# A fused soft-MoE, state-space and soft-MoE kernel: the column subtraction one projection later, loads deferred, tokens turned ahead of the combine weights

### What is the reference?

```python
def _layernorm(x, eps=1e-05):
    return (x - mean(x)) / sqrt(var(x) + eps)

def _L0_ffn_ref(x, gamma_x, gamma_slot, slot_embeds, w1, w2):
    xn = rms_norm(x, gamma_x)
    se = rms_norm(slot_embeds, gamma_slot)
    logits = einsum('bsd,etd->bset', xn, se)            # 256 tokens x 512 slots
    dispatch = softmax(logits, axis=1)                   # over tokens
    slots = einsum('bsd,bset->betd', xn, dispatch)
    h = gelu(slots @ w1, approximate=False)
    processed = h @ w2
    combine = softmax(logits.reshape(b, s, e * t), axis=-1)   # over slots
    return einsum('bnd,bsn->bsd', processed.reshape(b, e * t, d), combine)

def _L0_attn_ref(x, ...):
    xz = (layernorm(x) * ln_g + ln_b) @ in_w.T + in_b
    x_proj, z = xz[..., :128], silu(xz[..., 128:])
    y = causal_convolution(x_proj, kernel(A_log, B_param, C_param, log_dt)) * z
    return clip(y @ out_w.T + out_b + x, -10.0, 10.0)

x = x + 0.5 * _L0_ffn_ref(_layernorm(x), ...)            # x is 32 x 256 x 128
x = x + _L0_attn_ref(_layernorm(x), ...)
x = x + 0.5 * _L0_ffn_ref(_layernorm(x), ...)
```

### What was edited?

TensorE: `less_colmax` goes behind the second of four projections, and in FFN1 the turning of the mixer's tokens goes ahead of it; in FFN2 the gated projection goes behind the first of the four hidden tiles instead of the second. VectorE: the variance of the next tokens (and in FFN2 their statistics) goes ahead of the first row maximum, the mixer's variance ahead of the subtraction `E_dl`, with one-column memsets after each wait; parts of the set-up change step. ScalarE: the copy `mT` goes ahead of the first exponentials, and some loads go to its queue. GpSimd: the set-up goes into earlier steps, and the response in eight parts instead of four. SyncE: tokens are turned ahead of the combine weights, and x chunks 1 to 7 are loaded after the first token transposes instead of ahead of them. The loop of FFN1 starts at step 11 instead of 7.

```diff
-        FFN1 = dict(first=-3, loop_from=7, loop_to=NB - 3, last=NB + 2)
+        FFN1 = dict(first=-3, loop_from=11, loop_to=NB - 3, last=NB + 2)
@@ SyncE
                 if 0 <= i + 1 < NB:
                     transpose_slots(base, i + 1)
-                    transpose_weights(base, i + 1)
                 if 0 <= i + 3 < NB:
                     transpose_tokens(base, i + 3)
+                if 0 <= i + 1 < NB:
+                    transpose_weights(base, i + 1)
...
-            for c in range(XCH):
+            def load_x(c):
                 sp.dma_start(x[:, c * XB * TT:(c + 1) * XB * TT, :],
                              x_dram[:, c * XB * TT:(c + 1) * XB * TT, :]).then_inc(x_in_s[c], 16)
...
+            load_x(0)
+            sp.dma_start(raw_w1[:, :], w1).then_inc(w_w1, 16)
...
             for n in range(-2, NB):
                 turns(0, n - 1)
-                if n == 8:
+                for c in {-2: (1, 2), -1: (3, 4), 0: (5, 6, 7)}.get(n, ()):
+                    load_x(c)
+                if n == RESP:
...
@@ GpSimd
                 if i_is(i, -3):
-                    decay()
-                if i_is(i, 0):
+                    pool.wait_ge(se_floor, 1)
+                    pool.tensor_tensor(sef[:, :], ms[:, :], mhalf[:, :], ALU.pow).then_inc(se_scale, 1)
+                if i_is(i, 1):
                     pool.wait_ge(n2_s, 1)
                     pool.tensor_tensor(nrm[:, :], n2[:, :], mhalf[:, 0:1], ALU.pow).then_inc(nrm_s, 1)
                 xn_parts(0, i, par, has)
-                if i_is(i, -2):
+                combine_parts(0, i, par, has)
+                if i_is(i, -3):
                     pool.wait_ge(b2_s, 1)
...
                     w1_parts()
-                combine_parts(0, i, par, has)
+                    decay()
+                if i_is(i, -2):
+                    gains()
                 if has(-1):
                     mixer_tokens(i, 1 - par, has)
-                if i_is(i, 1):
-                    gains()
-                if type(i) is int and 2 <= i < 6:
+                if type(i) is int and 2 <= i < 2 + PARTS:
                     response(i - 2)
@@ ScalarE
                 if has(2):
                     combine_weights(0, i, has)
-                    slot_weights(0, i, has)
                 if has(-2):
                     act.wait_ge(mT_ps, i - 1)
                     act.activation(mT[:, :], bankT[:, 0, :], ACT.Copy).then_inc(mT_s, 1)
                 if has(2):
+                    slot_weights(0, i, has)
                     exact_slot_weights()
@@ VectorE
                     stats(i + 3)
                     dve.wait_ge(bn_s, i + 4)
+                    dve.memset(pause[:, :], 0.0)
+                    variance(base, i, nxt)
...
                     dve.wait_ge(mixed, i + 4)
+                    dve.memset(pause[:, :], 0.0)
+                    stats(i + 3)
+                    dve.wait_ge(bn_s, i + (NB + 4))
+                    dve.memset(pause[:, :], 0.0)
+                    variance(base, i, nxt)
                 if has(2):
                     row_maxima(base, i, 0)
-                if side:
-                    stats(i + 3)
-                    dve.wait_ge(bn_s, i + (NB + 4))
...
-                if has(3):
-                    variance(base, i, nxt)
                 if has(2):
                     row_maxima(base, i, 1)
...
                     mixer_stats(i)
                     dve.wait_ge(mbn_s, i)
+                    dve.memset(pause[:, :], 0.0)
+                    mixer_variance(i, nxt, has)
...
                     e.then_inc(Edl_s, 1)
-                if first and has(-1):
-                    mixer_variance(i, nxt, has)
@@ TensorE
                 if i_is(i, 2):
                     pe.wait_ge(inT_s, 1)
+                if has(2):
+                    pe.wait_ge(cmax_s, i + 3)
                 pe.wait_ge(xm_s, i - 1)
...
                 if has(0):
-                    hidden(base, i, has, HORDER[:2])
+                    hidden(base, i, has, HORDER[:1])
                 if side and not first:
                     project_gated(i, has)
                 if has(0):
-                    hidden(base, i, has, HORDER[2:])
+                    hidden(base, i, has, HORDER[1:])
...
                 if has(0):
                     project(base, i, 0)
-                if has(2):
-                    for t in range(TT):
-                        less_colmax(base, i, t)
                 if side and first:
                     turn_mixer(i, has)
                 if has(0):
                     project(base, i, 1)
+                if has(2):
+                    for t in range(TT):
+                        less_colmax(base, i, t)
+                if has(0):
                     project(base, i, 2)
```

More of the change, by code:

```diff
@@ L82, in macaron_kernel @@
     XPAD = 16
+    RESP = 12
+    PARTS = 8
     XCH = 8
@@ L139, in macaron_kernel @@
         turn = sb("turn", [P, 1])
+        pause = sb("pause", [P, 1])
         cscale = sb("cscale", [P, 1])
@@ L422, in load_toeplitz @@
                 sp.dma_start(toep_slot(c % RING)[:, :, part, :], src).then_inc(toep_s[c % RING], 16)
-            sp.dma_start(raw_se[:, :, :], slot_embeds.rearrange("e t d -> (e t) d")
-                         .rearrange("(s p) d -> p s d", p=P)).then_inc(w_se, 16)
-            for c in range(XCH):
+            def load_x(c):
                 sp.dma_start(x[:, c * XB * TT:(c + 1) * XB * TT, :],
                              x_dram[:, c * XB * TT:(c + 1) * XB * TT, :]).then_inc(x_in_s[c], 16)
[L429 to L443, removed]
@@ new lines, in _ @@
+            load_x(0)
+            sp.dma_start(raw_w1[:, :], w1).then_inc(w_w1, 16)
+            sp.dma_start(raw_w2[:, :, :], w2.rearrange("(k p) d -> p k d", p=P)).then_inc(w_w2, 16)
+            sp.dma_start(raw_in[:, :, :], in_w.rearrange("(r p) d -> p r d", p=P)).then_inc(w_io, 16)
+            sp.dma_start(grow[:, :], ln_g.partition_broadcast(P)).then_inc(w_io, 16)
+            sp.dma_start(brow[:, :], ln_b.partition_broadcast(P)).then_inc(w_io, 16)
+            for r in range(2):
+                sp.dma_start(inb[:, r:r + 1], in_b[r * P:(r + 1) * P].rearrange("(p o) -> p o", o=1))\
+                  .then_inc(w_io, 16)
@@ L446, in _ @@
+            sp.dma_start(raw_out[:, :], out_w).then_inc(w_io, 16)
+            sp.dma_start(obias[:, :], out_b.partition_broadcast(P)).then_inc(w_io, 16)
             for n in range(-2, NB):
                 turns(0, n - 1)
-                if n == 8:
+                for c in {-2: (1, 2), -1: (3, 4), 0: (5, 6, 7)}.get(n, ()):
+                    load_x(c)
+                if n == RESP:
                     sp.wait_ge(resp_s, 4)
                     sp.dma_start(resp_dram[:, :, :], respp[:, :, :]).then_inc(resp_out, 16)
-                if n == 9:
+                if n == RESP + 1:
@@ L454, in _ @@
                     sp.wait_ge(outT_s, 1)
-                if 9 <= n < 9 + 2 * EARLY:
-                    load_toeplitz((n - 9) // 2, (n - 9) % 2)
+                if RESP < n <= RESP + 2 * EARLY:
+                    load_toeplitz((n - RESP - 1) // 2, (n - RESP - 1) % 2)
             for c in range(EARLY, NCH):
@@ L500, in link @@
                 pool.wait_ge(pool_seq, count[0])
-            pool.wait_ge(se_floor, 1)
-            pool.tensor_tensor(sef[:, :], ms[:, :], mhalf[:, :], ALU.pow).then_inc(se_scale, 1)
             def decay():
@@ L537, in response @@
             def response(q):
-                n = NS // 4
+                n = NS // PARTS
                 pool.wait_ge(powers_s, (q + 1) * n)
@@ L630, in body1 @@
                     w1_parts()
-                combine_parts(0, i, par, has)
+                    decay()
+                if i_is(i, -2):
+                    gains()
                 if has(-1):
                     mixer_tokens(i, 1 - par, has)
-                if i_is(i, 1):
-                    gains()
-                if type(i) is int and 2 <= i < 6:
+                if type(i) is int and 2 <= i < 2 + PARTS:
                     response(i - 2)
-                if i_is(i, 6):
+                if i_is(i, 2 + PARTS):
                     response_parts()
@@ L678, in _ @@
         def _(act):
+            act.dma_start(raw_se[:, :, :], slot_embeds.rearrange("e t d -> (e t) d")
+                          .rearrange("(s p) d -> p s d", p=P)).then_inc(w_se, 16)
             act.dma_start(gslot[:, :], gamma_slot.partition_broadcast(P)).then_inc(w_g, 16)
@@ L681, in _ @@
             act.dma_start(gxcol[:, :], gamma_x.rearrange("(d o) -> d o", o=1)).then_inc(w_w1, 16)
+            for dst, src in ((Alog, A_log), (Bp, B_param), (Cp, C_param)):
+                act.dma_start(dst[:, :], src).then_inc(w_ssm, 16)
+            act.dma_start(ldt[:, :], log_dt.rearrange("(d o) -> d o", o=1)).then_inc(w_ssm, 16)
             act.wait_ge(w_se, 16)
@@ L685, in _ @@
             e.then_inc(se_sum, 1)
-            act.wait_ge(w_ssm, 64)
-            act.activation(expA[:, :], Alog[:, :], ACT.Exp).then_inc(ssm_exp, 1)
```

(50 more changed lines are left out.)

### What did one profiled run look like?

How to read it: one execution, slowest core, us unless ns; L and a number is a source line. 1 busy time by engine, 2 the same in 40 slices (tenths; PEclk the granted TensorE clock), 3 DMA queues, 4 the chain that set the end, 5 groups by cost and what they waited for, 6 DMA issues and landing times.

```text
span 1004.1 us, 23689 instructions
## 1 busy us (share of the span) xinstructions
PE 856.6 (85%) x8469; PEld 687.0 (68%) x8469; DVE 737.4 (73%) x2025; ACT 671.1 (67%) x969; POOL 647.9 (65%) x824
## 2 busy tenths in 40 slices
PE   1488888999999999999867379999999999999987
PEld 1255667777777777777767257777777777777775
DVE  3576777888888888888444467788888888888862
ACT  1367677778777787777425256777777777777762
POOL 2548888666766767667320666777777777777640
PEclk8699999999999999999979679999999999999999
DMA  7243244445544243423478033444444444444442
GB/s 197 59 78 54 42 74 86 85 95 115 118 98 101 53 76 76 76 55 60 93 204 230 13 65 65 78 86 86 86 87 86 86 86 86 86 86 86 87 81 48
DMA packets 297547, 88.11 MB, mean 88 GB/s; under 512 B 246048, under 2 KB 297376, under 8 KB 297504
## 3 DMA queue, kind: packets, MB, share of 16 engines
q1 hardware_dynamic: 297072, 87.42, 42.7%
q10 hardware_dynamic: 432, 0.13, 0.1%
HBM read 22.31 MB, written 4.39 MB: 27 GB/s over the span
## 4 chain that ended last, share of the span: by engine, by line
PE 38%; DVE 32%; issue 10%; ACT 6%; POOL 4%; DMA 3%; DVEq 1%; SPq 1%; POOLq 0%; ACTq 0%
PE bankP L1195 10%; DVE colmax L1018 7%; DVE rowmax L955 6%; PE bankS L1185 5%; DVE slots_n L1005 4%; PE bankL L1165 3%; DVE E_dl L1048 3%; DVE ncm L1022 2%; ACT E_dh L722 2%; PE bankP L343 2%; PE bankS L343 2%; DVE ncolmax L1025 2%; DVE nrowmax L957 2%; PE bankT L1241 2%; PE bankS L345 2%
## 5 line engine op out<-in xcount | busy, mean ns | idle before, releaser
L1195 PE MATMUL bankP<-w2s,hT 128*128 128x128 f32 x2048 | 262.9, 280 | 0.0
L1195 PEld LDWEIGHTS bankP<-w2s,hT 128*128 128x128 f32 x2048 | 244.9, 194 | 0.0
L714 ACT ACTIVATE E_c<-bankL,nrowmax,lscale 128x512 f32<-128x512 f32 x128 | 99.5, 778 | 103.4 <-DVE nrowmax L957 95.3
L722 ACT ACTIVATE E_dh<-bankL,lscale 128x512 f16<-128x512 f32 x128 | 81.0, 684 | 110.0 <-PE bankL L1165 110.0
L601 POOL TENSOR_TENSOR E_cp<-E_c,E_cp 128x1024 f16<-128x1024 f32 x64 | 136.3, 2129 | 5.1
L955 DVE TENSOR_REDUCE rowmax<-bankL 128x1 f32<-128x512 f32 x128 | 88.0, 688 | 54.1 <-PE bankL L345 54.0
L1048 DVE TENSOR_TENSOR E_dl<-bankL,E_dh 128x512 f16<-128x512 f32 x128 | 82.5, 686 | 55.2 <-ACT bankL L727 55.1
L583 POOL TENSOR_TENSOR xnp<-xn,zero 128x256 f16<-128x256 f32 x64 | 39.2, 612 | 88.6 <-DVE xn L1034 85.0
L1165 PE MATMUL bankL<-identb,ncolmax 128*128 128x128 bf16 x512 | 40.5, 224 | 64.8 <-DVE ncolmax L1025 64.8
L591 POOL TENSOR_TENSOR turn<-zero 128x1 f32<-128x1 f32 x64 | 12.4, 193 | 113.6 <-DVE slots_n L1005 113.2
L707 ACT ACTIVATE hT<-bankS,hscale 128x512 f32<-128x512 f32 x128 | 81.5, 684 | 4.0 <-PE bankS L345 3.1
(11 more groups left out here) (312 smaller groups left out, 2344.2 us busy)
## 6 DMA issues: line engine op xcount, KB each, us to landing
toep_early<-resp_dram SPq DMA_DIRECT2D x20, 512.0 KB, 4.6
toep_late<-resp_dram SPq DMA_DIRECT2D x12, 512.0 KB, 7.1
x<-in_L_attn_x SPq DMA_DIRECT2D x8, 512.0 KB, 7.3
out_x<-x SPq DMA_DIRECT2D x32, 128.0 KB, 2.0
xT<-xnp SPq DMA_TRANSPOSE x64, 2.9
sT<-slp SPq DMA_TRANSPOSE x64, 3.3
E_cT<-E_cp SPq DMA_TRANSPOSE x64, 4.5
raw_w<-in_L_ffn_w SPq DMA_DIRECT2D x2, 256.0 KB, 6.5
```

Of the source, the lines that this page charges most:

```text
L714: act.activation(E_c[:, t, :], bankL[:, t, :], ACT.Exp, bias=nrowmax[:, t:t + 1], scale=lscale[:, 0:1]).then_inc(Ec_s[t], 1)
L722: e = act.activation(E_dh[:, t, :], bankL[:, t, :], ACT.Exp, scale=lscale[:, 0:1])
L1195: e = pe.matmul(bankP[:, s * D:(s + 1) * D], hT[:, k, s * P:(s + 1) * P], w2s[:, k, :], start=(k == 0 and s == 0), stop=(k == HT - 1), ski ...
```

### How fast was the old version?

| what | before |
|---|---|
| time, median of 3 runs | 1006.46 us (1003.74 to 1007.16) |
| profiled execution: time, span | 1005.89 us, 1004.1 us |
| busy PE, PEld | 85%, 68% |
| busy DVE, ACT, POOL | 73%, 67%, 65% |
| one FFN1 step (`less_colmax` at 281.28 us and at 295.27 us) | 13.99 us |
| one FFN2 step (`less_colmax` at 703.55 us and at 716.25 us) | 12.70 us |
| PE busy in 250 to 350 us (FFN1), in 700 to 800 us (FFN2) | 93.38 us, 93.99 us |
| first matmul of the hidden layer | 49.55 us |

### Faster or slower?

Faster: a run takes 4.2% less time than it did.

| | before | after |
|---|---|---|
| time, median | 1006.02 us (4 runs) | 963.71 us (961.71 to 964.85, 4 runs) |
| ratio | | 0.958, interval 0.9555 to 0.9605 |
| span of the profiled execution | 1004.1 us | 962.9 us |
| busy DVE, ACT, POOL | 737.4, 671.1, 647.9 us | 734.3, 675.9, 646.6 us |

The page of the kernel after: span, busy time of the engines, and the shares of the chain that ended last.

What follows compares the result with a forecast made beforehand. TensorE, busy some 93.5% of each FFN stage, was taken to bound both; 12 us off in the head, 20 off in FFN1 and 6 on in FFN2 made 26 us off 1006.5, about 980 us, range 960 to 998 us.

Steps and rivals of the forecast that it cites:

- 12 in the head: Head, before the first logits: 10 us off from an earlier first token transpose, 2 from moving the response's gains.
- 20 in 31 FFN1 steps: FFN1: column-maximum and `procl` waits (0.63, 0.30 us) go, step 13.99 to about 13.3 us; 0.65 us times some 31 steps.
- 6 back in FFN2: FFN2: a new wait replaces the old one, 0.2 us more per step, 6 us over the stage.
- The step that failed in FFN1: FFN1: ScalarE's list behind the later subtraction comes close to binding and takes back 0.25 us; step about 13.3 us.
- The new wait in FFN2: FFN2: TensorE waits some 0.9 us for `mT` at the gated projection instead of 0.82 us; 0.2 us more per step.
- The gains: Head: the response's gains, moved from a step where GpSimd ended the chain of waits, add 2 us of saving.

### Why was the prediction right in direction and range, and 16 us too high?

The forecast was 980 us (960 to 998), faster; measured were 963.71 us against 1006.02, inside the range by 3.7 us. The forecast took 26 us off: 12 in the head (the stretch up to the first dispatch), 20 in 31 FFN1 steps, and 6 back in FFN2. Of the span, 8.8 us went in the head, 31.8 in these 31 steps and 1.3 in the convolution, and FFN2 took 0.7 more. So the direction and the places were right, and the size of FFN1's and FFN2's terms was not.

**The main cause: TensorE's waits for VectorE in FFN1 went, and its steady step fell from 13.97 to 13.04 us, because VectorE's variances were moved out of TensorE's way and the mixer's turn was put into what wait was left.** A step of before held 0.63 us of waiting for the column maximum and 0.30 us for `procl`, the VectorE subtraction behind a projection that a hidden tile's bank waits for; after the change the list of TensorE's waits in 240 to 430 us is empty. With VectorE's new order alone in the old kernel the step was 13.41 us, and the kernel took 985.12 us, 20 of the 42 us. With the subtraction put back ahead of the mixer's turn (and ScalarE's copy behind the exponentials), and all else of the change kept, the step was 13.41 us too and the kernel took 970.19 us, 6.5 us more than with the full change. The 17 steady steps give 16.1 us of the 31.8. The first 13, which also prepare the response, give 12.8, of which VectorE's order alone gave 5.4; the part of the other set-up moves, such as the response in eight parts, was not separated. The last step gives 2.9: it was 17.72 us with VectorE's order alone and with the turn put back, 15.71 with the turn ahead of the subtraction, and 14.82 with the second projection ahead of it too.

**In VectorE's part a meeting with GpSimd weighs most.** The mixer's variance is two aggregations and three `tensor_scalar` operations on 128x2 elements, of 0.15 to 0.17 us each where nothing holds them. Where the first `tensor_scalar` started inside GpSimd's 2.1 us subtraction `E_cp`, it took 1.81 us before and ended as `E_cp` did (301.58 and 301.56 us). Ahead of `E_dl` it took 0.17 us. Put back alone, it took 1.51 us again, TensorE waited 0.69 us a step for `procl`, the step grew by 0.59 us, and the kernel took 974.29 us, 10.6 more. What the other variance, moved ahead of the first row maximum, gave by itself was not separated. The Trainium skill's page "SBUF — State Buffer", section "Who interferes with whom", says that VectorE and GpSimd share one pair of SBUF ports, that a VectorE instruction in a two-port mode, which `tensor_scalar` can enter, contends for it, and that the one that did not issue first "fully blocks" (not throttle). The traces agree in the times: 0.17 us or 1.51 to 1.81 us for one instruction, and an end at that of GpSimd's. They do not show the mode an instruction ran in, so that this port is the reason is the page's account and not a measurement here.

**The step that failed in FFN1: ScalarE's list was to come close to binding behind the later subtraction and "take back 0.25 us" a step.** The forecast gave the step 13.3 us, 0.65 us less (its own terms, 0.63 and 0.30 less 0.25, make 0.68). ScalarE took back next to nothing: the step is 13.04 us, 0.93 less, and ScalarE itself still waits some 1.3 us a step for the mixer's turn (19.0 us in 15 times, 240 to 430 us). That the later subtraction and the earlier variance together remove both waits was right, but not how they share them. VectorE's order alone removed the wait for `procl` and brought the one for the column maximum down to 0.26 us. The rest went with the four transposes of the mixer's turn, which the prediction did not speak of. The second projection ahead of the subtraction gave a steady step nothing more: with the subtraction put back ahead of it, but still behind the turn, the step was 13.03 us.

**The new wait in FFN2 was right, its price was not.** Fewer tiles stand between the later subtraction and the gated projection, so TensorE was to wait some 0.9 us for the copy `mT` in place of 0.82 us for the column maximum, and the step to grow by 0.2 us. The wait is 0.84 us, the step 12.93 against 12.76 us. The two waits do not explain the growth, neither the forecast one (0.9 against 0.82) nor the measured one: about 0.1 us of it stands behind the wait, where the next hidden tile starts 0.54 us after the gated projection instead of 0.44, and the rest is open. With the subtraction put back that wait vanished and the step was 12.60 us. Over the whole stage 0.7 us were lost, not 6. The sum left out that VectorE's new order also helps FFN2: alone in the old kernel it made the stage 5.3 us shorter (397.08 against 402.37 us). Measured from there, the rest of the change costs FFN2 6.0 us.

**The head was nearly right.** Foreseen were 10 us from the x chunks loaded later and 2 from GpSimd's preparation of the response's gains in an earlier step; the first dispatch came 8.8 us earlier. With the x chunks alone put back ahead of the first transpose, that transpose went out at 19.55 us instead of 12.34, and the kernel took 970.42 us, 6.7 us more: these are the deferred loads. The gains do not belong to the stretch up to the first dispatch. The later FFN1 step that held them went from 20.71 to 18.43 us, and no run moved them alone.

**What the prediction left out** besides is the convolution, 88.82 us instead of 90.08. The runs put it between 87.71 and 91.14 us, and none isolated what moves it.

**That the subtraction goes behind the second projection is worth nothing in the total**: 963.03 us with it put back ahead, against 963.71, overlapping intervals. It is a trade and not idle: it costs FFN2 7.0 us, and saves 3.4 us in the first 13 FFN1 steps and 0.9 in the last one. The convolution too was 2.3 us longer with it put back, yet 1.1 us shorter than after the full change in the run with the subtraction ahead of the turn as well, so that part is not shown to be its doing. Why the first steps gain stays open, and so does what the later place in FFN1 alone, with the early one in FFN2, would give.

### What carries over to other kernels?

A wait names the engine that came last, not what made it late: look in that engine's list for small operations that took several times their usual duration, and at what another engine ran then. Moving five tiny operations from behind one subtraction to ahead of it was worth 0.59 us a step here. Before work is moved into a wait, ask what else in the same step could fill it at no cost to other waits: the turn's transposes did it in FFN1, while the moved subtraction opened a wait in FFN2, where the chain behind it was nearly tight (TensorE reached the gated projection 0.84 us ahead of the copy that it needs). And read a stage's first and last steps by themselves: here 12.8 of the 28.9 us that 30 FFN1 steps lost lay in the first 13, and the steady step alone does not tell why.

### What did the runs show of the hardware?

A VectorE `tensor_scalar` on two elements per partition takes 0.17 us in the kernel after, where it starts as one GpSimd instruction ends (14 times in 240 to 420 us). When it starts inside a 2.1 us GpSimd subtraction it took 1.80 to 1.94 us in the kernel before and 1.50 to 1.52 us in the run with the mixer's variance put back (13 times each), and in the executions shown it ended within 0.02 us of that subtraction. Its neighbour `nmean`, of 0.15 us, took 0.66 us in the kernel after and ended at 324.77 us, beside a 0.67 us GpSimd subtraction that ended at 324.74 us; there nothing waited for it. Yet `procl`, which reads PSUM and SBUF, ran inside `E_cp` in the kernel after (326.80 us, between 325.80 and 327.94 us) and took its usual 0.69 us: the same neighbour does not hold up each VectorE operation.
